# Third stage of a six-layer decoder kernel: the hop scores enter the memory scores as a product with the identity on TensorE in place of an addition on VectorE

## The chip, the cores and the metric

One core of one Trainium2 chip. The metric is the device time of one execution of the whole kernel in microseconds (us). All tensors are float32 unless a tile says otherwise.

## The reference, cut to what matters

The kernel computes two decoder layers on `x` (128 sequences of 64 positions, 128 wide): six sublayers, each followed by a residual sum and a layer norm. The change lies in the second sublayer, an mLSTM-like memory with 8 heads of 16, together with a term `k_hop` of relative positions:

```python
k_hop = jnp.einsum('bhvc,vmhc->bhvm', qh, pe)
qk = jnp.einsum('bhsd,bhtd->bhst', qh, k_scaled)
C = (qk + k_hop) * D
normalizer = jnp.maximum(jnp.abs(jnp.sum(C, axis=-1, keepdims=True)), jnp.exp(-max_log_D))
Cn = C / (normalizer + EPS)
h = Cn @ vh
```

`D` is the decay matrix, an exponential of gate sums less their row maximum.

## The kernel before

The work is cut into tiles of 128 tokens (2 sequences), `NT` = 64 tiles. The program has stages, one after the other: the first attention; the hop products (`k_hop`, written to DRAM as `hop_dram`, 512 values for each token); the **third stage**, which for each tile computes the memory sublayer and then the attention and the router logits of the first expert layer; then routing and experts, the second layer's attentions (here called stage five), and the last experts.

Every engine runs its own instruction list in order, and waits on semaphores by hand-written calls (`after(engine, signal.of(tile))`). In the third stage each engine's list is a loop over periods `i`. A period works on several tiles at once: the memory of tile `i+1` is scored and weighed, its heads of tile `i` are normed, and the attention of tiles `i-1` to `i-3` is at its different steps. The loop body holds 8 periods; 8 periods stand unrolled on each side of it. The order within a period is the order of the code. The places to know, with the line numbers of the profile:

- SyncE, `load_hops` (L574 to L579): loads `c_two` and then `hop_in` of tile `i+3`. It is released when the buffer's last reader, of tile `i+1`, is done.
- TensorE: L984 transposes the decayed scores (`probs`) of tile `i+1`; L911 weighs the attention's values; L995 weighs the memory's values; L1006 makes the memory scores of tile `i+2` in `scores_ps[:, 0]`; L1012 transposes `xn` of tile `i`. In the next period follow L936 and L925 (projections), L905 (transpose of attention weights, first half), L919 and L949 (output projection, after ScalarE's copy `o_T`), L953 and L954 (gate maxima), L959 to L972 (small products), L905 again, L883 and L896 (the next attention scores), then L984.
- VectorE: L1622 and L1624 (row maximum, difference) make the decay's logarithm, L1661 `cmax`, **L1664 adds the hop scores to the memory scores** and writes `probs`, L1668 adds a gate bias, L1616 to L1549 finish the head norm, and **L1677 multiplies `probs` by the decay**.
- ScalarE: L1289 copies `h_T`, L1270 is the attention's exponential, L1295 squares, L1282 copies values, L1274 copies the transposed weights, L1303 copies `o_T`, L1330 is the exponential of the decay, L1340 copies the transposed memory weights.

`ident` is a 128x128 float32 identity in `consts`.

Of the kernel before, what the change touches and what calls it, by code (L numbers as in the profile page):

```python
# [29 lines left out]
ALU = mybir.AluOpType  # L30
# [10 lines left out]
NR = 2  # L41
V = 4
U = 2
# [57 lines left out]
def build(nc, T, out):  # L101
# [6 lines left out]
    with ExitStack() as ctx:  # L108
# [24 lines left out]
        ident, ident16, causal16 = const("ident"), const16("ident16"), const16("causal16")  # L133
# [4 lines left out]
        scores_ps = ps("scores_ps", [P, U, NR, 512])  # L138
# [16 lines left out]
        turned, probs = both("turned", H * S), both("probs", H * S)  # L155
# [35 lines left out]
        c_in, c_two, hop_in = both("c_in", D), both("c_two", NB * D), both("hop_in", MH * S)  # L191
# [5 lines left out]
        g_diag, decay = both("g_diag", MH * S), both("decay", MH * S)  # L197
# [74 lines left out]
        zeroed = sem("constants_set")  # L272
# [22 lines left out]
        c_loaded = [sem(f"c_loaded{u}") for u in range(U)]  # L295
        x_loaded, RING = in_loaded + c_loaded, 16 * NT // UN
# [62 lines left out]
        def first(name, per=1):  # L359
            return Signal(sem(name), 0, per)  # L360

        def again(signal, per=1):
# [6 lines left out]
        m_spread, m_scored, m_v_ready, m_turned, m_copied, m_weighed = (  # L369
            first(k) for k in ("m_spread", "m_scored", "m_v_ready", "m_turned", "m_copied", "m_weighed"))  # L370
        m_shift, decayed, mixed, h_squared, m_rstd = (
            first("m_shift", 5), first("decayed", 2), first("mixed", 19), first("h_squared"), first("m_rstd", 4))
        xn_turned, xn_copied, f_roped, f_rotated, f_added, f_spread, f_values, f_v_copied = (
            first(k, 2 if k == "f_added" else 1) for k in ("xn_turned", "xn_copied", "f_roped", "f_rotated", "f_added", "f_spread",
                                                          "f_values", "f_v_copied"))
# [82 lines left out]
        def after(eng, *signals):  # L458

            counts = [n if isinstance(n, int) else eng.to_reg(n) for _, n in signals]  # L460
            for (signal, _), n in zip(signals, counts):
                if not isinstance(n, int) or n > 0:
                    eng.wait_ge(signal, n)
# [36 lines left out]
        def _(sp):  # L500
# [69 lines left out]
                sp.dma_start(c_in[u], tile_rows(c_flat, n)).then_inc(in_loaded[u], 16)  # L570

            def load_hops(n, u):
                after(sp, m_shift.of(n - 2, 4), m_v_ready.of(n - 2))
                two = c_flat[bass.ds(n * P, P), :].rearrange("(b t) d -> t b d", b=NB)  # L574
                for par in range(2):
                    sp.dma_start(c_two[u][S * par:S * par + S].rearrange("p (b d) -> p b d", b=NB), two)\
                      .then_inc(c_loaded[u], 16)
                sp.dma_start(hop_in[u], tile_rows(hop_dram, n)).then_inc(c_loaded[u], 16)
# [146 lines left out]
        def _(pe):  # L725
# [130 lines left out]
            with pe.Fori(0, S // U) as r:  # L856
# [6 lines left out]
                for u in range(U):  # L863
# [6 lines left out]
                    for g in range(NR):  # L870
                        last = pe.matmul(scores_ps[0:B, u, g, 0:4 * S], hx_T[u][64 * g:64 * g + 64, 0:B],
                                         hop_bd[u][64 * g:64 * g + 64, :], start=True, stop=True,
                                         skip_group_check=True)
# [57 lines left out]
            def period(i, j):  # L931
                u, j4 = j % U, j % 4
                if live(i - 1):
                    after(pe, xn_copied.of(i - 1), m_shift.of(i, 2), f_rotated.of(i - 2))
                    for k in range(4):
                        last = pe.matmul(heads_ps[:, P * k:P * k + P], f_w[:, k, :], h_T[1 - u], start=True, stop=True,  # L936
                                         skip_group_check=True)
# [13 lines left out]
                if live(i + 1):  # L951
# [3 lines left out]
                              start=False, stop=True).then_inc(gm_ready.sem, 1)  # L955
# [8 lines left out]
                if live(i + 7):  # L964
                    after(pe, xc_copied.of(i + 7))
                    for k, src in enumerate((xT_ring, cT_ring, cT_ring)):
                        last = pe.matmul(mix_ps[:, 0:16], src[(j + 7) % 8], g_w[:, k, :], start=(k == 0), stop=(k == 2),
                                         skip_group_check=True)
# [20 lines left out]
                if live(i + 1):  # L989
                    after(pe, m_copied.of(i + 1), m_v_ready.of(i + 1), gated.of(i + 7), block_done.of(i + 5) if j4 == 2 else gated.of(i + 7),  # L990
                          mixed.of(i, 5))
                    for g in range(4):
                        for b in range(NB):
# [4 lines left out]
                                             skip_group_check=True)  # L998
                    last.then_inc(m_weighed.sem, 1)
                if live(i + 2):  # L1000
                    after(pe, (zeroed, U + 1), m_spread.of(i + 2), m_shift.of(i + 1, 4), m_copied.of(i + 1))
                    keys = k_ring[u][:, 0:MH // NR * P].rearrange("p (h t) -> p h t", t=P)
                    for g in range(NR):
                        rows = slice(64 * g, 64 * g + 64)
                        for b in range(NB):
                            last = pe.matmul(scores_ps[S * b:S * b + S, 0, g, 0:256],  # L1006
                                             xT_ring[(j + 2) % 8][rows, S * b:S * b + S], keys[rows, :, S * b:S * b + S],
                                             start=True, stop=True, skip_group_check=True)
                    last.then_inc(m_scored.sem, 1)
                if live(i):  # L1010
                    after(pe, mixed.of(i), f_logits_copied.of(i - 4), f_v_copied.of(i - 1))
# [428 lines left out]
        def _(dve):  # L1440
# [186 lines left out]
            def period(i, j):  # L1627
# [29 lines left out]
                if live(i + 1):  # L1657
                    decay_logs(i + 1, 1 - u)
                    after(dve, block_done.of(i + 1 + 3 - (j + 1) % 4))
                    key_at, key_half = MH * ((j + 1) % 4), ((j + 1) // 4) % 2  # L1660
                    dve.tensor_tensor(cmax[1 - u], csum4[key_half][:, key_at:key_at + MH], row_max[0][:, 0:MH], ALU.add)\  # L1661
                       .then_inc(m_shift.sem, 1)
                    after(dve, m_scored.of(i + 1), m_turned.of(i), (c_loaded[1 - u], RING + 24 * (i + 1 - (1 - u)) + 48))
                    dve.tensor_tensor(probs[0][:, 0:512].rearrange("p (g n) -> p g n", g=NR), scores_ps[:, 0, :, 0:256],  # L1664
                                      hop_in[1 - u].rearrange("p (g n) -> p g n", g=NR), ALU.add).then_inc(m_shift.sem, 1)
                if live(i + 7):
                    after(dve, gates_ready.of(i + 7), block_done.of(i + 4) if j4 == 1 else gated.of(i + 6))
                    dve.tensor_tensor(gates4[:, 16 * ((j + 7) % 4):16 * ((j + 7) % 4) + 16], mix_ps[:, 0:16], g_row[:], ALU.add)\  # L1668
# [4 lines left out]
                    dve.tensor_tensor(z[u], z[u], xb_ring[j], ALU.add).then_inc(mixed.sem, 1)  # L1673
                    stats5(mixed, 11, 0, i, u, z[u])
                if live(i + 1):
                    after(dve, decayed.of(i + 1, 1), m_shift.of(i + 1, 4))
                    dve.tensor_tensor(probs[0][:, 0:512], probs[0][:, 0:512], decay[1 - u], ALU.mult).then_inc(m_shift.sem, 1)  # L1677
                if live(i - 3):
                    apply5(f_norm, 2, 1 - u, x_out[1 - u], y[1 - u], f_rstd.of(i - 3), h_turned.of(i - 5),
                           (xn_stored[1 - u], 16 * (i - 3 - (1 - u)) + 32))  # L1680
# [506 lines left out]
```

## Time and profile before

| | |
|---|---|
| Median of 3 runs | 4131.79 us (4114.9 to 4133.13) |
| Profiled execution | 4115.69 us, span of its instructions 4113.5 us |
| Busy share of the span | TensorE 69%, VectorE 59%, GpSimd 46%, ScalarE 39% |
| Third stage, busy of 1015 us | TensorE 802, VectorE 793, GpSimd 610, ScalarE 458 us |
| TensorE's granted clock | 0.855 over the span, 0.83 in the third stage |

The granted clock is the mean share of full speed over a stretch; at any moment the records show one of two levels, 1.2 GHz (0.5) or 2.4 GHz (1.0). A busy share alone does not tell what ends a period: for that the waits and the order of time must be read.

### The profile page before, as it was taken

How to read it: one execution, taken by the hardware profiler on the slowest of the kernel's cores; microseconds unless marked ns; L12 is line 12 of the kernel's file. 1: busy time of each engine (PE TensorE's matmuls, PEld its weight loads, DVE VectorE, ACT ScalarE, POOL GpSimd, SP SyncE). 2: the span in 40 equal slices, each digit the busy share in tenths (PEclk: the TensorE clock that was granted, in tenths of full speed). 3: DMA queues.
4: the chain of work that ended last, by engine and by line, in shares of the span. 5: the costliest groups of instructions: out<-in, count | busy, mean ns of one | idle time of the engine just before them, and what ended most of it. 6: DMA issues, size and time to landing. Idle time of an engine off the chain costs nothing.

```text
span 4113.5 us, 92034 instructions
## 1 busy us (share of the span) xinstructions
PE 2848.6 (69%) x27504; PEld 1910.9 (46%) x27505; DVE 2433.5 (59%) x7020; ACT 1603.5 (39%) x3994; POOL 1878.1 (46%) x2306
## 2 busy tenths in 40 slices
PE   3999999758777887774038878888888850166600
PEld 2666666435444555542026646666666630155500
DVE  2777777438887778886001137777777761144455
ACT  2666666324544444442013335555555520011100
POOL 4222222016665556662740036666666616511167
PEclk9999999968988779885569989999999975599855
DMA  2111111441111111110222211111111102211133
GB/s 54 41 40 40 39 38 42 150 131 42 46 47 41 47 40 47 40 40 20 77 72 68 78 36 30 27 29 28 27 27 28 27 11 64 67 54 56 54 83 87
DMA packets 282376, 207.13 MB, mean 50 GB/s; under 512 B 61730, under 2 KB 246455, under 8 KB 281904
## 3 DMA queue, kind: packets, MB, share of 16 engines
q1 hardware_dynamic: 262960, 164.88, 13.6%
q0 software_dynamic: 19200, 39.62, 3.5%
q8 instruction: 105, 1.72, 0.2%
q14 instruction: 111, 0.91, 0.1%
HBM read 114.99 MB, written 90.18 MB: 50 GB/s over the span
## 4 chain that ended last, share of the span: by engine, by line
issue 21%; PE 13%; POOL 11%; DVE 7%; POOLq 0%; DMA 0%; ACT 0%; DVEq 0%; ACTq 0%
PE scores_ps L1043 3%; POOL rows L2049 2%; POOL shared L2147 2%; POOL got L2094 2%; POOL norm_rstd L1993 2%; POOL shared L1997 1%; PE heads_ps L1050 1%; PE desk_ps L1050 1%; PE scores_ps L1159 1%; DVE row_max L1567 1%; PE scores_ps L1161 1%; PE heads_ps L1159 1%; PE desk_ps L1159 1%; DVE shared L1902 1%; POOL k_bd L1997 1%
## 5 line engine op out<-in xcount | busy, mean ns | idle before, releaser
L1993 POOL TENSOR_TENSOR norm_rstd<-norm_veps,minus_half 128x1 f32<-128x1 f32 x384 | 233.5, 608 | 509.8 <-DVE norm_veps L1549 509.8
L2049 POOL DMA_INDIRECT rows<-e_in,slot_put x256 | 249.0, 973 | 164.0 <-issue 107.4
L1274 ACT ACTIVATE turned<-scores_ps 128x512 f32<-128x512 f32 x384 | 227.7, 593 | 174.2 <-PE scores_ps L905 168.3
L1567 DVE TENSOR_REDUCE row_max<-scores_ps 128x8 f32<-128x512 f32 x384 | 262.2, 683 | 28.1 <-issue 13.8
L1270 ACT ACTIVATE probs<-probs 128x512 f32<-128x512 f32 x384 | 240.8, 627 | 91.6 <-DVE probs L1569 91.1
L1569 DVE TENSOR_TENSOR probs<-scores_ps,row_max 128x512 f32<-128x512 f32 x384 | 265.5, 691 | 13.2
L905 PE MATMUL scores_ps<-consts,probs 128*128 128x128 f32 x1536 | 250.8, 288 | 16.6 <-ACT probs L1270 12.7
L1202 ACT ACTIVATE probs<-probs 128x512 f32<-128x512 f32 x256 | 161.3, 630 | 136.6 <-DVE probs L1488 134.2
L1486 DVE TENSOR_REDUCE row_max<-scores_ps 128x8 f32<-128x512 f32 x256 | 174.9, 683 | 61.2 <-PE scores_ps L756 56.4
L905 PEld LDWEIGHTS scores_ps<-consts,probs 128*128 128x128 f32 x1536 | 183.9, 148 | 27.3 <-ACT probs L1270 18.3
L1902 DVE COPY shared<-turned_ps 128x256 f32<-128x256 f32 x72 | 30.5, 424 | 263.9 <-PE turned_ps L1151 263.9
L2137 POOL TENSOR_TENSOR o_rstd<-o_veps,minus_half 128x2 f32<-128x2 f32 x72 | 49.9, 693 | 293.7 <-DVE o_veps L1922 293.7
L1488 DVE TENSOR_TENSOR probs<-scores_ps,row_max 128x512 f32<-128x512 f32 x256 | 177.0, 691 | 8.8
L1985 POOL TENSOR_TENSOR shared<-k_raw,consts 128x1024 f32<-128x1024 f32 x32 | 60.7, 1897 | 239.1 <-issue 225.4
L1151 PE MATMUL turned_ps<-consts,shared 128*128 128x128 f32 x144 | 32.8, 316 | 196.3 <-issue 196.3
L1206 ACT ACTIVATE turned<-scores_ps 128x512 f32<-128x512 f32 x256 | 144.7, 595 | 61.5 <-PE scores_ps L765 61.5
L1985 POOL TENSOR_TENSOR k_bd<-k_raw,consts 128x1024 f32<-128x1024 f32 x32 | 60.7, 1897 | 232.4 <-issue 226.1
L1432 ACT ACTIVATE shared<-scores_ps,o_b,o_g 128x128 f32<-128x128 f32 x144 | 58.0, 453 | 276.0 <-PE scores_ps L1179 276.0
L1358 ACT ACTIVATE shared<-scores_ps,e_b 128x512 f32<-128x512 f32 x128 | 87.9, 687 | 195.8 <-PE scores_ps L1043 195.8
L911 PE MATMUL turned_ps<-v_bd,turned 128*64 128x18 f32 x4096 | 153.8, 219 | 12.7 <-ACT turned L1274 12.7
L765 PE MATMUL scores_ps<-consts,probs 128*128 128x128 f32 x1024 | 151.2, 280 | 16.1 <-ACT probs L1202 16.1
L911 PEld LDWEIGHTS turned_ps<-v_bd,turned 128*64 128x64 f32 x4096 | 140.9, 147 | 42.9 <-ACT turned L1274 25.6
(337 smaller groups left out, 8303.6 us busy)
## 6 DMA issues: line engine op xcount, KB each, us to landing
hop_dram<-shared SPq DMA_DIRECT2D x64, 256.0 KB, 2.1
hop_in<-hop_dram SPq DMA_DIRECT2D x64, 256.0 KB, 3.0
rows<-zero_rows SPq DMA_DIRECT2D x64, 144.0 KB, 1.9
shared<-rows SPq DMA_DIRECT2D x72, 128.0 KB, 2.1
moe<-shared SPq DMA_DIRECT2D x72, 128.0 KB, 1.9
rows<-zero_rows SPq DMA_DIRECT2D x64, 128.0 KB, 1.8
c_in<-in_ctx SPq DMA_DIRECT2D x128, 64.0 KB, 1.9
c_two<-in_ctx SPq DMA_DIRECT2D x128, 64.0 KB, 2.2
```

Source lines behind the costliest of these rows:

```text
L765: last = pe.transpose(scores_ps[:, a, g, P * k:P * k + P], probs[a][:, P * hp:P * hp + P], ident)
L905: last = pe.transpose(scores_ps[:, a, g, P * k:P * k + P], probs[a][:, P * hp:P * hp + P], ident)
L911: last = pe.matmul(heads_of[a][S * b:S * b + S, 18 * hp:18 * hp + 18], turned[a][:, P * hp + S * b:P * hp + S * b + S], v[:, 36 * hp + 18 ...
L1202: act.activation(half, half, ACT.Exp, scale=SCALE).then_inc(exp_ready[a], 1)
L1270: act.activation(half, half, ACT.Exp, scale=scale).then_inc(at.exped.sem, 1)
L1274: act.activation(turned[a][:, 512 * g:512 * g + 512], scores_ps[:, a, g, :], ACT.Identity)\
L1486: dve.tensor_reduce(best, sc, AX, ALU.max).then_inc(sub_ready[a], 1)
L1488: dve.tensor_tensor(probs[a][:, 512 * g:512 * g + 512].rearrange("p (h t) -> p h t", t=S), sc, best.unsqueeze(2).broadcast_to([P, 8, S]), ...
L1567: dve.tensor_reduce(best, sc, AX, ALU.max).then_inc(at.shift.sem, 1)
L1569: dve.tensor_tensor(probs[a][:, 512 * g:512 * g + 512].rearrange("p (h t) -> p h t", t=S), sc, best.unsqueeze(2).broadcast_to([P, 8, S]), ...
L1993: pool.tensor_tensor(n_rstd[:, k, u, :], n_veps[:, k, u, :], minus_half[:, 0:1], ALU.pow).then_inc(sig.sem, 1)
L2049: pool.indirect_dma_start(out=rows, out_offset=bass.IndirectOffsetOnAxis(ap=slot_put[:, c, U * n + i:U * n + i + 1], axis=0), in_=put_rows ...
```

## The change

VectorE's addition L1664 is gone. TensorE first writes the hop scores into the PSUM banks as a product of the identity with `hop_in` (two products of 128x256, one for each bank), and the four score products, which began a bank before (`start=True`), now accumulate onto it. VectorE's multiplication by the decay reads the sum from PSUM. The signal `m_shift` has 4 steps for a tile in place of 5, and the load of the next `hop_in` is released by `m_scored` in place of `m_shift`.

```diff
-            first("m_shift", 5), first("decayed", 2), first("mixed", 19), first("h_squared"), first("m_rstd", 4))
+            first("m_shift", 4), first("decayed", 2), first("mixed", 19), first("h_squared"), first("m_rstd", 4))
...
             def load_hops(n, u):
-                after(sp, m_shift.of(n - 2, 4), m_v_ready.of(n - 2))
+                after(sp, m_scored.of(n - 2), m_v_ready.of(n - 2))
...
                 if live(i + 2):
-                    after(pe, (zeroed, U + 1), m_spread.of(i + 2), m_shift.of(i + 1, 4), m_copied.of(i + 1))
+                    after(pe, m_copied.of(i + 1), m_shift.of(i + 1), (c_loaded[u], RING + 24 * (i + 2 - u) + 48))
+                    for g in range(NR):
+                        pe.matmul(scores_ps[:, 0, g, 0:256], ident, hop_in[u][:, 256 * g:256 * g + 256], start=True, stop=False,
+                                  skip_group_check=True)
+                    after(pe, (zeroed, U + 1), m_spread.of(i + 2))
...
-                                             start=True, stop=True, skip_group_check=True)
+                                             start=False, stop=True, skip_group_check=True)
...
-                    after(dve, m_scored.of(i + 1), m_turned.of(i), (c_loaded[1 - u], RING + 24 * (i + 1 - (1 - u)) + 48))
-                    dve.tensor_tensor(probs[0][:, 0:512].rearrange("p (g n) -> p g n", g=NR), scores_ps[:, 0, :, 0:256],
-                                      hop_in[1 - u].rearrange("p (g n) -> p g n", g=NR), ALU.add).then_inc(m_shift.sem, 1)
...
-                    after(dve, decayed.of(i + 1, 1), m_shift.of(i + 1, 4))
-                    dve.tensor_tensor(probs[0][:, 0:512], probs[0][:, 0:512], decay[1 - u], ALU.mult).then_inc(m_shift.sem, 1)
+                    after(dve, decayed.of(i + 1, 1), m_scored.of(i + 1), m_turned.of(i))
+                    dve.tensor_tensor(probs[0][:, 0:512].rearrange("p (g n) -> p g n", g=NR), scores_ps[:, 0, :, 0:256],
+                                      decay[1 - u].rearrange("p (g n) -> p g n", g=NR), ALU.mult).then_inc(m_shift.sem, 1)
```

TensorE's list at the end of a period of the loop, with the semaphores that each row waits for; before:

```order
L995 MATMUL turned_ps<-m_vbd,turned 64x34 x7
L1006 MATMUL scores_ps<-k_bd,e_T 64x256 [waits m_shift,m_copied,m_spread,constants_set]
L1006 MATMUL scores_ps<-k_bd,e_T 64x256 x3
L1012 MATMUL desk_ps<-consts,xn 128x128 [waits f_v_copied,mixed]
L936 MATMUL heads_ps<-h_T,ffn_attn_w 128x128 [waits f_rotated,m_shift,xn_copied]
```

and of the change, at the same place (`e_T` is the ring of transposed tokens, `k_bd` the spread keys; L1003 is the new product, L1010 and L1016 are the former L1006 and L1012):

```order
L995 MATMUL turned_ps<-m_vbd,turned 64x34 x7
L1003 MATMUL scores_ps<-hop_in,consts 128x256 [waits c_loaded1,m_shift,m_copied]
L1003 MATMUL scores_ps<-hop_in,consts 128x256
L1010 MATMUL scores_ps<-k_bd,e_T 64x256 [waits m_spread,constants_set]
L1010 MATMUL scores_ps<-k_bd,e_T 64x256 x3
L1016 MATMUL desk_ps<-consts,xn 128x128 [waits f_v_copied,mixed]
```

Two full-width products stand between the memory's weighing and its scores, ahead of the transpose of `xn`; nothing else of TensorE's list moved.

VectorE's list from the decay's logarithm to the multiplication, before:

```order
L1624 TENSOR_TENSOR decay<-heads_ps,row_max 128x512 [waits m_shift]
L1661 TENSOR_TENSOR cmax<-csum,row_max 128x8 [waits block_done]
L1664 TENSOR_TENSOR probs<-scores_ps,hop_in 128x512 [waits c_loaded1,m_turned,m_scored]
L1668 TENSOR_TENSOR gates<-turned_ps,gate_bias 128x16 [waits gated,gates_ready]
L1616 TENSOR_TENSOR z<-xb,h_rstd 128x128 [waits m_rstd]
L1673 TENSOR_TENSOR z<-z,r_gate 128x128 [waits xb_added,mixed]
L1545 BN_STATS norm_stat<-z 128x6 [waits mixed]
L1547 BN_AGGR norm_mv<-norm_stat 128x2 [waits mixed,weights_turned]
L1549 TENSOR_SCALAR norm_veps<-norm_mv 128x1 [waits mixed]
L1677 TENSOR_TENSOR probs<-probs,decay 128x512 [waits m_shift,decayed]
```

and of the change (all lines below the edit stand 4 or 1 higher):

```order
L1628 TENSOR_TENSOR decay<-heads_ps,row_max 128x512 [waits m_shift]
L1665 TENSOR_TENSOR cmax<-csum,row_max 128x8 [waits block_done]
L1669 TENSOR_TENSOR gates<-turned_ps,gate_bias 128x16 [waits gated,gates_ready]
L1620 TENSOR_TENSOR z<-xb,h_rstd 128x128 [waits m_rstd]
L1674 TENSOR_TENSOR z<-z,r_gate 128x128 [waits xb_added,mixed]
L1549 BN_STATS norm_stat<-z 128x6 [waits mixed]
L1551 BN_AGGR norm_mv<-norm_stat 128x2 [waits mixed,weights_turned]
L1553 TENSOR_SCALAR norm_veps<-norm_mv 128x1 [waits mixed]
L1678 TENSOR_TENSOR probs<-scores_ps,decay 128x512 [waits m_turned,m_scored,decayed]
```

The addition's row is gone, and its waits for the scores and the buffer stand at the multiplication; the rest keeps its order.

## Rows read from the trace of the kernel before

**Rows 1.** Stretches of time (from:to us, length): busy time by engine, clock, DMA.
```profile
core 0: us, PE busy (x) PEld busy (x) DVE busy (x) ACT busy (x) POOL busy (x), PEclk, DMA share, GB/s
885.00:1900.00 1015.00, 802.08 (x7114) 502.17 (x7113) 793.17 (x2509) 457.73 (x1197) 610.11 (x758) 0.83 0.15 42
1692.41:1706.58 14.17, 10.44 (x116) 6.87 (x112) 12.30 (x39) 6.52 (x18) 9.77 (x12) 0.98 0.17 48
1706.58:1720.86 14.28, 11.85 (x112) 7.07 (x104) 12.39 (x39) 6.54 (x18) 9.77 (x12) 0.86 0.18 47
1702.50:1706.00 3.50, 2.38 (x17) 1.56 (x15) 3.36 (x10) 2.68 (x8) 2.76 (x3) 1.00 0.00 0
1706.20:1709.40 3.20, 3.20 (x18) 1.26 (x20) 2.23 (x8) 0.23 (x1) 1.45 (x2) 0.50 0.59 156
1740.20:1743.60 3.40, 1.72 (x19) 1.35 (x18) 3.19 (x16) 2.69 (x8) 2.23 (x6) 1.00 0.00 0
1743.80:1747.00 3.20, 3.20 (x8) 1.59 (x8) 2.10 (x7) 0.30 (x1) 3.20 (x2) 0.50 0.00 0
1364.92:1384.46 19.54, 17.34 (x112) 11.38 (x104) 12.36 (x38) 6.34 (x18) 10.31 (x13) 0.50 0.17 42
2430.00:3340.00 910.00, 812.33 (x9010) 548.89 (x9008) 704.53 (x1955) 508.24 (x1332) 568.86 (x752) 0.97 0.10 27
```

**Rows 2.** The multiplication (L1677) and the addition (L1664): durations, first and last start.
```profile
L1677 DVE TENSOR_TENSOR probs<-probs,decay x64: 691/693/711, 898.7 to 1871.8; 128x512 f32<-128x512 f32 x64
L1664 DVE TENSOR_TENSOR probs<-scores_ps,hop_in x64: 676/682/687, 897.2 to 1869.8; 128x512 f32<-128x512 f32 x64
```

**Rows 3.** Timeline of VectorE in a tile at full clock: start us, length us.
```profile
1702.74 0.69 DVE L1622 TENSOR_REDUCE row_max<-heads_ps 128x8 f32<-128x512 f32 x1
...
1704.30 0.68 DVE L1664 TENSOR_TENSOR probs<-scores_ps,hop_in 128x512 f32<-128x512 f32 x1
1704.90 0.16 DVE L1668 TENSOR_TENSOR gates<-turned_ps,gate_bias 128x16 f32<-128x16 f32 x1
```

**Rows 4.** Timeline of TensorE in the same tile, in brackets its idle time and releaser.
```profile
1693.16 0.66 PE L984 MATMUL scores_ps<-consts,probs 128*128 128x128 f32 x4
...
1695.86 0.33 PE L1012 MATMUL desk_ps<-consts,xn 128*128 128x128 f32 x1
...
1698.21 0.66 PE L905 MATMUL scores_ps<-consts,probs 128*128 128x128 f32 x4
...
1700.90 0.49 PE L949 MATMUL turned_ps<-ffn_attn_w,o_T 128*128 128x128 f32 x2 [1.93 <-ACT o_T L1303]
1701.23 1.02 PE L953 MATMUL heads_ps<-g_diag,consts 128*128 128x512 f32 x2
1702.09 0.38 PE L954 MATMUL heads_ps<-consts 128*128 128x512 bf16 x1
...
1704.22 0.66 PE L905 MATMUL scores_ps<-consts,probs 128*128 128x128 f32 x4
```

**Rows 5.** Timeline of ScalarE in the same tile.
```profile
1699.29 0.31 ACT L1295 ACTIVATE h_sq<-h_mid 128x128 f32<-128x128 f32 x1 [1.55 <-DVE h_mid L1605]
...
1700.09 0.60 ACT L1274 ACTIVATE turned<-scores_ps 128x512 f32<-128x512 f32 x1
...
1704.92 0.60 ACT L1274 ACTIVATE turned<-scores_ps 128x512 f32<-128x512 f32 x1 [0.33 <-PE scores_ps L905]
```

**Rows 6.** Timeline of TensorE two tiles later, at full clock.
```profile
1732.86 0.66 PE L905 MATMUL scores_ps<-consts,probs 128*128 128x128 f32 x4
...
1735.89 0.66 PE L984 MATMUL scores_ps<-consts,probs 128*128 128x128 f32 x4
```

**Rows 7.** Timeline of ScalarE in a tile with a table load.
```profile
1424.91 1.28 ACT L1270 ACT_TABLE_LOAD   x1
```

**Rows 8.** Waits of TensorE in the third stage: us, times, longest.
```profile
PE heads_ps L936 <- issue: 16.0, 5, 3.7
```

**Rows 9.** Groups of TensorE in stage five: busy us, mean ns, idle before.
```profile
L888 PE MATMUL scores_ps<-fm,consts 128*128 128x512 f32 x256 | 125.9, 614 | 0.0
```

## The prediction

> **What bounds the kernel now.** I read the stretches first. The third stage takes 1015 of 4113.5 us, with TensorE busy 802 and VectorE 793 us, and a granted clock of 0.83 [rows 1]. The multiplication starts 64 times between 898.7 and 1871.8 us [rows 2], so a tile takes 973.1/63 = 15.45 us. No tile is the mean tile, though. At a clock of 0.98 a tile takes 14.17 us with VectorE busy 12.30; in the next TensorE is busy 1.41 us more (11.85 against 10.44), at a clock of 0.86, and the tile takes only 0.11 us more; at 1.2 GHz throughout a tile takes 19.54 us [rows 1]. So at full clock VectorE's list ends the tile and TensorE has slack, and at half clock TensorE ends it.
>
> Where the slack sits, the timelines show. TensorE's longest wait in the full-clock tile is 1.93 us at L949, for ScalarE's `o_T` [rows 4]; but ScalarE itself sat 1.55 us until VectorE's `h_mid` [rows 5]. VectorE thus holds ScalarE, and ScalarE holds TensorE.
>
> TensorE's own loop, without that hold, sums up as follows. From L949 (1700.90) to the second L905 (1704.22) 3.32 us [rows 4]; from there to the next L984 3.03 us (1732.86 to 1735.89) [rows 6]; from L984 (1693.16) to L1012 (1695.86) 2.70; from L1012 to the first L905 (1698.21) 2.35 [rows 4]. The way from L905 through ScalarE to L949: L905 to its copy L1274 0.70 (1704.22 to 1704.92), and from that copy to L949 0.81 (1700.09 to 1700.90) [rows 4, 5]. Together 12.91 us, 1.26 below 14.17.
>
> **The change, part by part.**
>
> *VectorE's addition.* 64 of 682 ns fall away [rows 2]. What the list gives back is the step from its start to the next start, 1704.90 - 1704.30 = 0.60 us [rows 3]. VectorE's loop goes from 14.17 to 13.57. The decay product now reads PSUM and SBUF in place of SBUF twice; the addition had just such operands and took 682 ns against 693 [rows 2], so it costs nothing more. Its new wait, for the scores, is for a product of the period before.
>
> *TensorE's product.* No row shows 128x256 in float32 at full width. L953 with 512 columns takes 1702.09 - 1701.23 = 0.86 us until the next product starts [rows 4], and the new pair has 512 columns together. The other bound is stage five's float32 product of this kind: 614 ns for each of its 256 records, two records for 512 columns, 1.23 us if nothing of their overlap counts [rows 9]. The low end cannot be nothing, since TensorE's list is in order and the product stands ahead of L1012. I take 0.86, from the same stage and from start to start; at half clock twice that, 1.72.
>
> What is queued behind it: the memory scores, L1012, and through ScalarE's `h_T` all of the next period. Nothing hides it but the 1.26 us of slack, and VectorE's shorter list takes 0.60 of that away. TensorE's loop becomes 12.91 + 0.86 = 13.77 us, above VectorE's 13.57. TensorE takes over as the bound at either clock. At full clock a tile goes from 14.17 to 13.77.
>
> *Waits and loads.* The product waits for `hop_in` of tile `i+2`, which VectorE needed a period later. But its load is issued in the period before, and its release moves from the addition to ScalarE's copy of the values, which comes earlier. I cost it at nothing; if it came late, it would be TensorE that waits.
>
> *What else is in a tile.* In each fourth tile (`j4 == 1` in the code, for the logarithm of the gates) ScalarE loads a table for 1.28 us ahead of the exponential that L905 waits for [rows 7]. VectorE's hold hides it now. Later it lies on the loop by something between 0 and 1.28; I take 0.6, which is 0.15 for each tile. At 5 loop boundaries TensorE stands 16.0 us [rows 8], 0.25 for each of 63 tiles; it stays. The loop is then 13.77 + 0.15 + 0.25 = 14.17 us.
>
> *The clock.* This decides the sign. A tile at half clock has 19.54 - 12.91 = 6.63 us more than TensorE's loop, so of each us at 1.2 GHz 0.34 us are lost; with the product it is (6.63 + 0.86)/(19.54 + 1.72) = 0.35. If s is the share of time at half clock, a tile takes P = loop/(1 - 0.35 s). Checked on the kernel before: clock 0.83 is s = 0.34, (12.91 + 0.40)/(1 - 0.34 x 0.34) = 15.05 against 15.45 measured; the missing 0.40 is VectorE's hold in the full-clock tiles. I add 0.1 for what is left of such holds.
>
> What brings the clock down? There are two kinds of fall. At 1743.8 it is 0.50 after a stretch with TensorE busy 1.72 of 3.40 us, at the wait for `o_T`; at 1706.2 it is 0.50 after 2.38 of 3.50 us, with the narrow gate products and the waits for ScalarE [rows 1]. The first kind should nearly go: the product pushes TensorE's list toward `o_T`, so the 1.93 us of waiting becomes about 1.93 - 0.86 = 1.07. The second kind stays, since nothing is added between L954 and L896. Each remaining fall costs time at once, for lack of slack. Stage five, with two 128x512 float32 products in each tile, runs with TensorE busy 812 of 910 us at 0.97 [rows 1, 9]; the third stage would come to about (10.44 + 0.86)/13.77 = 82% in a full-clock tile, against 74% now. I take half of today's share, s = 0.16 (clock 0.92), between today's 0.34 and stage five's 0.06.
>
> **The sum.** P = 14.17/(1 - 0.35 x 0.16) + 0.1 = 15.11 us, 0.34 less than 15.45; over 63 tiles -21 us. No other stage changes. From the profiled execution, 4115.69 (span 4113.5), that gives 4094. The median is 4131.79 and the lowest of its runs 4114.9, so the profile lies at the low end; I count from the middle of the two, 4124, and get 4103.
>
> The Trainium skill ("TensorE: Matmul & The Clock Gate", on clock oscillation in real kernels and on why this matters) says that the clock falls when TensorE stands idle for long between bursts, and that short gaps leave it up. The trace does not agree: in the tile ahead of 1706.2 the longest gap of TensorE was 1.93 us, and the clock fell. By that rule only the loop boundaries would bring it down, and the product, which shortens none of them, would leave it as it is; that is rival 1.
>
> **The rivals.**
>
> 1. *Clock as it is (slower).* s stays 0.34: P = 14.17/(1 - 0.35 x 0.34) + 0.1 = 16.18, +0.73 x 63 = +46 us, 4170. For it speaks that falls of the second kind keep their place, and that tiles at half clock become longer by 1.72. Against it, that the product adds work ahead of the other kind. The sign turns where P = 15.45, at s = 0.22, a clock of 0.89. Chance 0.2.
> 2. *Clock as in stage five.* s = 0.06: P = 14.57, -55 us, 4069. For it speaks the busy share of 82%; against it the boundaries and the second kind. Chance 0.2.
> 3. *The saving and the product cancel.* s between 0.20 and 0.24, or the product at 1.23 in place of 0.86 with s = 0.16 (P + 0.39, +4 us): 4117 to 4132. For it speaks that 0.60 leaves the engine that will no longer be the bound. Chance 0.15.
> 4. My forecast, s from 0.09 to 0.20, 4080 to 4117. Chance 0.45.
>
> **How the numbers follow.** A measurement of this kernel tells about 0.5%, 21 us, from no change. Of the forecast's 0.45 a little over half is faster by more than that, 0.25; with rival 2 that is 0.45. The rest of it and rival 3 are the same, 0.35. Rival 1 is slower, 0.2. The range reaches from stage five's clock at the low runs, 4060, to nearly all of rival 1, 4165.
>
> **What would show it.** Of the profile after: the third stage's clock (0.92; below 0.89 the change loses); L1003 at 0.86 us from its first start to L1010's at full clock; tiles at full clock at 13.8 us, with TensorE's wait at L949 near 1 us in place of 1.93; hardly any wait of TensorE for `hop_in`. Falls of the clock at `o_T` should be rare. If full-clock tiles stay at 14.17, VectorE's hold is elsewhere than I think; if L949 still waits 1.9 us, so is the slack.

## The result and the profile after

| | before | with the change |
|---|---|---|
| Median (range, runs) | 4115.43 us (4105.47 to 4133.13, 10) | 4098.26 us (4084.05 to 4112.38, 10) |
| Ratio, 95% interval | | 0.9956 (0.9938 to 0.9973) |
| Profiled execution (span) | 4115.69 us (4113.5) | 4112.38 us (4110.4) |
| Full-clock tile, mean tile | 14.17, 15.45 us | 13.87, 15.21 us |

The change saves 0.44%, some 17 us. That is within the 0.5% that was to be called no change, though the interval does not reach 1. The profiled execution of the change is the slowest of its ten, so its mean tile is at the high end.

The multiplication's instances in the changed kernel (durations in ns, first and last start, who waited) give the mean tile, (1860.8 - 902.4)/63 = 15.21 us, where [rows 2] gave 15.45:

```profile
L1678 DVE TENSOR_TENSOR probs<-scores_ps,decay x64: 690/691/693, 902.4 to 1860.8; 128x512 f32<-128x512 f32 x64
```

The stretches of the changed kernel, with the columns of [rows 1]: the whole stage, two tiles at full clock (the second with the table load), a tile mostly at half clock, and two stretches around a fall of the clock:

```profile
885.00:1900.00 1015.00, 832.42 (x7422) 531.70 (x7422) 757.17 (x2456) 458.54 (x1205) 591.85 (x761) 0.88 0.15 42
1035.06:1048.93 13.87, 11.44 (x117) 7.45 (x116) 11.84 (x41) 6.52 (x20) 9.29 (x13) 1.00 0.17 50
1048.93:1063.55 14.62, 11.95 (x123) 7.93 (x126) 11.92 (x41) 9.36 (x23) 9.01 (x12) 1.00 0.17 47
1090.98:1111.77 20.79, 18.59 (x117) 11.71 (x116) 12.13 (x41) 6.41 (x20) 9.34 (x13) 0.59 0.14 39
1087.50:1091.00 3.50, 2.38 (x16) 1.50 (x14) 2.90 (x11) 2.77 (x8) 2.93 (x4) 1.00 0.55 151
1091.60:1094.80 3.20, 3.20 (x34) 1.88 (x28) 2.57 (x12) 0.60 (x1) 1.12 (x2) 0.50 0.04 12
```

TensorE's busy time rose by 30 us and VectorE's fell by 36. TensorE is now busy 832 of 1015 us at 0.88, against 802 at 0.83. The last two rows are the second kind of fall, as the prediction calls it: TensorE busy 2.38 of 3.50 us ahead of it, to the hundredth what [rows 1] showed before.

TensorE's timeline in the full-clock tile, in the place of [rows 4], with two rows of the tile's end behind it:

```profile
1036.12 0.65 PE L984 MATMUL scores_ps<-consts,probs 128*128 128x128 f32 x4
...
1038.23 1.13 PE L1003 MATMUL scores_ps<-hop_in,consts 128*128 128x256 f32 x4
1039.29 0.66 PE L1010 MATMUL scores_ps<-k_bd,e_T 64*64 64x256 f32 x8
1039.89 0.33 PE L1016 MATMUL desk_ps<-consts,xn 128*128 128x128 f32 x1
1040.76 1.16 PE L936 MATMUL heads_ps<-h_T,ffn_attn_w 128*128 128x128 f32 x8 [0.55 <-ACT h_T L1293]
...
1042.23 0.66 PE L905 MATMUL scores_ps<-consts,probs 128*128 128x128 f32 x4
...
1043.77 0.49 PE L949 MATMUL turned_ps<-ffn_attn_w,o_T 128*128 128x128 f32 x2 [0.77 <-ACT o_T L1307]
...
1047.09 0.66 PE L905 MATMUL scores_ps<-consts,probs 128*128 128x128 f32 x4
...
1049.99 0.66 PE L984 MATMUL scores_ps<-consts,probs 128*128 128x128 f32 x4
```

and the same loop's part on ScalarE, beside [rows 5]:

```profile
1041.78 0.31 ACT L1299 ACTIVATE h_sq<-h_mid 128x128 f32<-128x128 f32 x1 [0.56 <-DVE h_mid L1609]
...
1042.95 0.60 ACT L1278 ACTIVATE turned<-scores_ps 128x512 f32<-128x512 f32 x1
```

The product begins without a wait for its load. The wait at L949 is 0.77 us where it was 1.93, and ScalarE's wait for `h_mid` 0.56 where it was 1.55. The tile can be laid out in the prediction's pieces (the forecast in brackets): L984 to L1016 3.77 us (2.70 + 0.86), to L905 2.34 (2.35), to ScalarE's copy 0.72 (0.70), to L949 0.82 (0.81), to the second L905 3.32 (3.32), to the next L984 2.90 (3.03). Such pieces always add up to the tile, here 13.87 us; what they tell is where it differs from the forecast, at the product and in the last piece. What ends the tile is told by the waits. Followed back from the multiplication at 1048.93 us, the way goes over VectorE's wait of 0.35 us for ScalarE's `decay`, then over TensorE's waits for ScalarE (L967 0.42, L949 0.77, L936 0.55) and ScalarE's for TensorE in turn, down to L1016; no wait on it is for VectorE. In the kernel before, the same way back from the multiplication at 1706.58 us stays on VectorE, but for GpSimd's power of the norm. So TensorE's list with its ways through ScalarE ends the tile, as forecast; that it has no slack left is shown by e3.

What was not forecast stands on GpSimd and VectorE. These are GpSimd's rows in the full-clock tile of the kernel before, with VectorE's rows at the same time:

```profile
1692.45 1.05 POOL L1993 TENSOR_TENSOR norm_rstd<-norm_veps,minus_half 128x1 f32<-128x1 f32 x1 [1.36 <-DVE norm_veps L1549]
```
```profile
1692.41 0.69 DVE L1677 TENSOR_TENSOR probs<-probs,decay 128x512 f32<-128x512 f32 x1
1693.02 0.34 DVE L1553 TENSOR_SCALAR x_out<-y,norm_mv,norm_rstd 128x128 f32<-128x128 f32 x1
1693.54 0.35 DVE L1553 TENSOR_SCALAR r_tmp<-z,norm_mv,norm_rstd 128x128 f32<-128x128 f32 x1 [0.18 <-POOL norm_rstd L1993]
```

and these of the changed kernel:

```profile
1034.79 0.54 POOL L1995 TENSOR_TENSOR norm_rstd<-norm_veps,minus_half 128x1 f32<-128x1 f32 x1 [0.57 <-DVE norm_veps L1553]
```
```profile
1035.06 0.69 DVE L1678 TENSOR_TENSOR probs<-scores_ps,decay 128x512 f32<-128x512 f32 x1 [0.35 <-ACT decay L1334]
1035.67 0.34 DVE L1557 TENSOR_SCALAR x_out<-y,norm_mv,norm_rstd 128x128 f32<-128x128 f32 x1
1035.92 0.34 DVE L1557 TENSOR_SCALAR r_tmp<-z,norm_mv,norm_rstd 128x128 f32<-128x128 f32 x1
```

GpSimd's small power of the norm took 1.05 us beside a multiplication that read two SBUF operands, and 0.54 when the multiplication read PSUM. `r_tmp` came 0.52 us after `x_out` before, 0.25 after. Here the multiplication also starts later against GpSimd's row; only a run with the addition kept (e8, below) separates the two.

### The profile page after: what moved, and what is told of

It reads as the page before. It is cut to its first block, busy times and chain, and to the rows that moved or that the text cites. A ratio compares the mean times of both kernels' runs of the same rounds, so it can differ in the third digit from the quotient of the medians.

```text
span 4110.4 us, 92550 instructions
## 1 busy us (share of the span) xinstructions
PE 2877.3 (70%) x27760; PEld 1936.0 (47%) x27761; DVE 2394.2 (58%) x6956; ACT 1599.7 (39%) x3994; POOL 1858.3 (45%) x2306
## 4 chain that ended last, share of the span: by engine, by line
issue 22%; POOL 13%; PE 12%; DVE 4%; POOLq 1%; DMA 0%; ACT 0%; DVEq 0%; ACTq 0%; SPq 0%
PE scores_ps L1047 3%; POOL rows L2051 2%; POOL k_bd L1999 2%; POOL got L2096 2%; POOL shared L2149 2%; POOL shared L1999 2%; POOL norm_rstd L1995 1%; PE desk_ps L1054 1%; PE heads_ps L1054 1%; PE scores_ps L1163 1%; PE scores_ps L1165 1%; PE desk_ps L1163 1%; PE heads_ps L1163 1%; DVE shared L1904 1%; DVE e_T L1817 1%
## 5 line engine op out<-in xcount | busy, mean ns | idle before, releaser
L1995 POOL TENSOR_TENSOR norm_rstd<-norm_veps,minus_half 128x1 f32<-128x1 f32 x384 | 211.8, 552 | 483.3 <-DVE norm_veps L1553 483.3
L905 PE MATMUL scores_ps<-consts,probs 128*128 128x128 f32 x1536 | 247.6, 285 | 13.8 <-ACT probs L1274 12.9
L905 PEld LDWEIGHTS scores_ps<-consts,probs 128*128 128x128 f32 x1536 | 178.8, 145 | 24.4 <-ACT probs L1274 18.5
L2096 POOL DMA_INDIRECT got<-moe,got_at x128 | 127.7, 997 | 72.1 <-POOL got_at L2092 50.8
```

The lines of the kernel that those rows point to most:

```text
L905: last = pe.transpose(scores_ps[:, a, g, P * k:P * k + P], probs[a][:, P * hp:P * hp + P], ident)
L1995: pool.tensor_tensor(n_rstd[:, k, u, :], n_veps[:, k, u, :], minus_half[:, 0:1], ALU.pow).then_inc(sig.sem, 1)
L2096: pool.indirect_dma_start(out=got[u][:, D * k:D * k + D], out_offset=None, in_=moe0, in_offset=bass.IndirectOffsetOnAxis(ap=got_at[u][:, k ...
```

## The experiments

The theory tested: two loops, and the longer ends a full-clock tile. VectorE's is 14.17 us before; TensorE's is 12.91 us by the prediction, and longer by the product. Upon that comes a loss by the clock. Rivals are that the saving alone is worth nothing (TensorE bound already), that the operand's place does all, and that the clock or the load's release does it. A tile reaches from one start of VectorE's multiplication by the decay to the next. Full-clock tiles below are medians of the tiles at a granted clock of at least 0.98; the clock is the mean granted clock from the first to the last of the 64 multiplications.

| run | median us (range, runs) | ratio (95%) | full-clock tile | mean tile | clock |
|---|---|---|---|---|---|
| before | 4115.43 | 1 | 14.17 | 15.45 | 0.83 |
| change | 4098.26 | 0.9956 (0.9938 to 0.9973) | 13.87 | 15.21 | 0.90 |
| e1_product_only | 4117.64 (4103.98 to 4134.17, 12) | 0.9995 (0.9978 to 1.0012) | 14.16 | 15.32 | 0.91 |
| e2_no_hops | 4058.45 (4046.0 to 4064.46, 5) | 0.9831 (0.981 to 0.9851) | 13.38 | 14.52 | 0.89 |
| e3_product_twice | 4150.34 (4140.84 to 4157.7, 6) | 1.0083 (1.0055 to 1.0112) | 14.73 | 15.89 | 0.92 |
| e4_product_late | 4045.2 (4032.89 to 4047.06, 5) | 0.98 (0.9778 to 0.9821) | 13.39 | 14.17 | 0.92 |
| e5_filled_waits | 4046.54 (4042.25 to 4052.9, 5) | 0.9816 (0.9796 to 0.9835) | 13.87 | 14.22 | 0.97 |
| e6_late_and_filled | 4020.62 (4010.93 to 4024.07, 5) | 0.9769 (0.9739 to 0.9798) | 13.39 | 13.80 | 0.96 |
| e7_loads_late | 4092.81 (4074.17 to 4120.31, 12) | 0.995 (0.9926 to 0.9974) | 13.87 | 14.70 | 0.93 |
| e8_sum_in_psum | 4094.56 (4078.65 to 4117.73, 12) | 0.9959 (0.9941 to 0.9977) | 13.90 | 14.74 | 0.90 |

The kernel before had a median of 4121.69 us (17 runs) beside e1, e2, e4 and e5, and of 4117.36 (22 runs) beside e3, e6, e7 and e8. The profiled executions of e7 and e8 lie near the low end of their runs (spans 4076.1 and 4076.3), so their mean tiles are low and their clocks high for their medians; the full-clock tile does not depend on that.

### e1: the product without the saving

```diff
 (before)
...
+                    for g in range(NR):
+                        pe.matmul(scores_ps[:, 0, g, 0:256], ident, hop_in[u][:, 256 * g:256 * g + 256], start=True, stop=True,
+                                  skip_group_check=True)
```

The addition on VectorE stays; the product waits for its load as in the change, and its result is overwritten by the scores.

> The kernel before, with VectorE's addition kept, and with the change's two 128x256 products added at the same place on TensorE; their result is overwritten by the score products, so they are work without use. My theory (VectorE ends a full-clock tile at 14.17 us; TensorE's loop, 12.91 us and now 13.97 with the product at the 1.06 us measured, fits below it; the denser list keeps the clock up): full-clock tiles of 14.2 us, a third-stage clock of 0.88 to 0.90 as in the change, a mean tile of 15.3 to 15.5, and a time within 0.3% of the kernel before. Rival A, the whole gain is the clock and the shorter VectorE list gives nothing: as fast as the change, 17 us below before. Rival B, the higher clock is a bystander and the product is a plain cost of 1.06 us or more in each tile that TensorE ends: a third-stage clock of 0.83, 40 to 60 us above before.

Time and full-clock tile are those of before, 14.16 against 14.17, although TensorE has the whole product more to do. So TensorE had slack for it at full clock. The clock rose from 0.83 to 0.91, in every execution (0.866 to 0.877 over the whole kernel, against 0.852 to 0.860 before), and the time did not fall. At half clock there was no such slack: the three longest tiles of e1 take 20.3 to 20.5 us at a clock of 0.58, where one at 0.50 throughout took 19.54 before [rows 1]. That the product took back there what the better clock gave is the likely reason; no run separates the two.

### e2: the saving without the product

```diff
 (the change)
-                    for g in range(NR):
-                        pe.matmul(scores_ps[:, 0, g, 0:256], ident, hop_in[u][:, 256 * g:256 * g + 256], start=True, stop=False,
-                                  skip_group_check=True)
...
-                                             start=False, stop=True, skip_group_check=True)
+                                             start=True, stop=True, skip_group_check=True)
```

The hop scores are left out of the computation.

> The change without its product: the hop scores are left out of the computation altogether, neither added on VectorE nor on TensorE. This is the saving alone. My theory: full-clock tiles of 13.6 to 13.7 us (VectorE's 14.17 less 0.60), but the clock stays at 0.83 or goes lower, since both kinds of falls stay; a mean tile of 15.0 to 15.1 us, 20 to 30 us below the kernel before. Rival A (the clock is everything): no faster than before. Rival B (the saving is everything, the clock nothing): 0.60 us for each of 63 tiles, 38 us below before.

The saving alone is worth 63 us, about twice and more what was expected, and the clock did not stay but rose to 0.89. The full-clock tile is 13.38, below the 13.57 of VectorE's loop in the prediction. The change, which adds the product to this kernel, is longer by 0.49 us a tile at full clock and by 0.69 in the mean; by the medians (4098.26 - 4058.45) it gives back 40 us of the 63, by the ratios (0.9956 - 0.9831) 51.

What ends this tile is not one engine. Three rows of the full-clock tile that starts at 1078.25 us, from the timelines of ScalarE, TensorE and VectorE:

```profile
1084.87 0.31 ACT L1296 ACTIVATE h_sq<-h_mid 128x128 f32<-128x128 f32 x1 [1.51 <-DVE h_mid L1606]
1086.48 0.49 PE L949 MATMUL turned_ps<-ffn_attn_w,o_T 128*128 128x128 f32 x2 [1.35 <-ACT o_T L1304]
1091.64 0.69 DVE L1675 TENSOR_TENSOR probs<-scores_ps,decay 128x512 f32<-128x512 f32 x1 [0.29 <-ACT decay L1331]
```

VectorE still releases ScalarE and through it TensorE, but its multiplication now waits 0.29 us for ScalarE's `decay`, which stands behind TensorE's second L905. The way from `h_mid` (1084.54) over L949 and back takes 7.10 us; VectorE's own list took 7.62 there before (1698.96 to 1706.58) and is 0.60 shorter now, which comes to 7.02.

### e3: the product twice

```diff
 (the change)
-                    for g in range(NR):
+                    for g in range(2 * NR):
+                        g = g % NR
```

> The change with its two products made twice (the second pair writes the same values over the first). My theory (in the change TensorE's loop ends every tile): full-clock tiles of 13.87 + 0.9 to 1.1 = 14.8 to 14.9 us, at a third-stage clock of 0.90 to 0.95, since TensorE is denser; a mean tile of 15.8 to 16.1 against 15.21, 40 to 55 us above the change. Rival (the clock pays for the product): at most 10 us above the change.

The second pair of products costs 14.73 - 13.87 = 0.86 us of a full-clock tile, and 52 us in all. The chain that has no slack for it is TensorE's. The four products begin 1.92 us before the scores:

```profile
966.16 1.99 PE L1004 MATMUL scores_ps<-hop_in,consts 128*128 128x256 f32 x8
968.08 0.66 PE L1011 MATMUL scores_ps<-k_bd,e_T 64*64 64x256 f32 x8
```

So a pair is 0.86 us, the value that the prediction took, and 0.20 come once at this place, whatever the number of pairs.

### e4: the product in another place

```diff
 (the change)
...
+                                             start=True, stop=False, skip_group_check=True)
                 if live(i):
...
                     pe.transpose(desk_ps[:, 0:P], xn[u], ident).then_inc(xn_turned.sem, 1)
+                if live(i + 2):
+                    for g in range(NR):
+                        last = pe.matmul(scores_ps[:, 0, g, 0:256], ident, hop_in[u][:, 256 * g:256 * g + 256], start=False, stop=True,
+                                         skip_group_check=True)
+                    last.then_inc(m_scored.sem, 1)
```

The product ahead of the scores is gone. The scores begin the bank and the identity product is added to them, behind the transpose of `xn`, where TensorE waits 0.55 us for ScalarE's `h_T` in the change.

> The change with the two products moved behind the transpose of xn, so that they run while TensorE waits 0.55 us for ScalarE's h_T; the score products now open the bank and the hop products accumulate onto them. My theory: the product's 1.06 us on TensorE's loop shrinks to about 0.5, the full-clock tile goes from 13.87 to about 13.65, where VectorE's list and ScalarE's decay exponential end it, with the clock at 0.88 to 0.92; 10 to 20 us below the change. Rival: TensorE's order makes no difference because another engine sets 13.87 us: as fast as the change.

It gains more than expected: 2.0% against before, and the full-clock tile is that of e2, 13.39, with the product in it. TensorE's timeline in such a tile:

```profile
970.82 0.33 PE L1012 MATMUL desk_ps<-consts,xn 128*128 128x128 f32 x1
970.99 1.03 PE L1015 MATMUL scores_ps<-hop_in,consts 128*128 128x256 f32 x4
971.85 1.05 PE L936 MATMUL heads_ps<-h_T,ffn_attn_w 128*128 128x128 f32 x8
...
975.29 0.49 PE L949 MATMUL turned_ps<-ffn_attn_w,o_T 128*128 128x128 f32 x2 [1.30 <-ACT o_T L1308]
```

The wait for `h_T` is filled. The transpose to L936 takes 1.03 us where it took 0.87 in the change, so 0.86 us of product lengthen TensorE's list by 0.16. The wait at L949 is back at 1.30, so TensorE has slack again, and as in e2 the multiplication waits for `decay` (0.28 us). By the medians e4 is 13 us faster than e2, which lacks the product (the intervals of the ratios just touch), with a clock of 0.92 against 0.89 at the same full-clock tile.

### e5: fillers in two of TensorE's waits

```diff
 (the change)
+                    if live(i - 2):
+                        after(pe, a3.shift.of(i - 2))
+                        pe.matmul(scores_ps[:, 1, 1, 0:128], ident, consts[:, 0:128], start=True, stop=True, skip_group_check=True)
                     after(pe, xc_copied.of(i + 7))
...
+                    after(pe, f_logits_copied.of(i - 4), f_v_copied.of(i - 1))
+                    pe.matmul(desk_ps[:, 256:512], ident, consts[:, 0:256], start=True, stop=True, skip_group_check=True)
                     after(pe, a3.copied.of(i - 2))
```

The two products are read by nobody. They stand between L954 and L896, where the second kind of fall begins: one before L967, one before L883.

> The change with two filler products without use in the waits of the second kind: 128x128 columns of float32 before the gate products wait for ScalarE's copy e_out (0.42 us idle), and 128x256 before the next attention scores wait for ScalarE's copy of the transposed weights (0.69 us idle). They add about 0.2 and 0.45 us of streaming, hidden in the waits. My theory (the falls that are left come after this light stretch): they become rare, the third stage's clock goes to 0.93 or more, the mean tile from 15.21 to 14.3 to 14.8 us, 25 to 55 us below the change. Rival (the falls have to do with something else, the clock stays at 0.88): no gain, or up to 0.3 us for each tile lost, 0 to 20 us above the change.

The full-clock tile is unchanged at 13.87, 55 of the 63 tiles now run at full clock, against 36 in the change (46 in e7, the same but for the release of a load), and the kernel is 52 us faster than the change. Over the whole kernel every execution of e5 has a clock of 0.884 or more, and none of the change or of e7 one above 0.880. Stretches of e5 (columns as above), the stage and one tile:

```profile
902.00:1797.60 895.60, 764.66 (x7360) 502.19 (x7364) 726.87 (x2379) 441.46 (x1161) 573.11 (x735) 0.97 0.16 46
968.89:982.75 13.86, 12.09 (x121) 7.99 (x120) 11.83 (x40) 6.51 (x20) 9.29 (x13) 1.00 0.19 49
```

The stage of the change, from 902.4 to 1860.8 us, had TensorE busy 790.14 us at 0.90. TensorE does 0.65 us more work in each full-clock tile (12.09 against 11.44), and still the mean tile is 0.99 us shorter. The clock falls 7 times in the stage, where it fell 26 times in the change, and no fall is left that comes behind the wait at L883. The gain is the clock's alone.

### e6: e4 and e5 together

The edits of e4 and e5 in one kernel.

> Both helps together: the products behind the transpose of xn (4045 us by itself) and the filler products in the waits ahead of the gate products and the next scores (4047 us by itself). My theory (one shortens TensorE's loop to below VectorE's list, the other keeps the clock up; they add in part): full-clock tiles of 13.4 to 13.5 us, a third-stage clock of 0.94 or more, a mean tile of 13.7 to 13.9, 4015 to 4030 us. Rival (both only take away the same falls of the clock): 4040 to 4050 us, no better than either.

The two gains add up for the most part. At 0.9769 of before this is the fastest version measured: 52 of 63 tiles at full clock, which takes 13.39 us for a tile.

### e7: the loads released as before

```diff
 (the change)
-                after(sp, m_scored.of(n - 2), m_v_ready.of(n - 2))
+                after(sp, m_shift.of(n - 2), m_v_ready.of(n - 2))
```

> The change with the release of the hop buffer's load put back from the scores' signal to VectorE's last step of the tile that used it (one wait on SyncE, about 3 us later in a tile). My theory (the load has a whole tile of time either way): the change's time, within 0.2%, and no wait of TensorE for hop_in. Rival (the earlier load is part of the gain): 5 to 20 us above the change.

The ratio is that of the change within the intervals, and the full-clock tile is the same. The release of the load has no part in the result.

### e8: the place of the operand alone

```diff
 (before)
-                    dve.tensor_tensor(probs[0][:, 0:512].rearrange("p (g n) -> p g n", g=NR), scores_ps[:, 0, :, 0:256],
+                    dve.tensor_tensor(scores_ps[:, 0, :, 0:256], scores_ps[:, 0, :, 0:256],
                                       hop_in[1 - u].rearrange("p (g n) -> p g n", g=NR), ALU.add).then_inc(m_shift.sem, 1)
...
-                    dve.tensor_tensor(probs[0][:, 0:512], probs[0][:, 0:512], decay[1 - u], ALU.mult).then_inc(m_shift.sem, 1)
+                    dve.tensor_tensor(probs[0][:, 0:512].rearrange("p (g n) -> p g n", g=NR), scores_ps[:, 0, :, 0:256],
+                                      decay[1 - u].rearrange("p (g n) -> p g n", g=NR), ALU.mult).then_inc(m_shift.sem, 1)
```

VectorE still adds, but leaves the sum in PSUM, and the multiplication reads it there. TensorE gets nothing.

> The kernel before with both VectorE instructions kept, but the addition writes its sum back to PSUM and the multiplication by the decay reads it there, so that the multiplication no longer has two operands in SBUF. The profiles so far show GpSimd's small power operation for the norm at 1.05 us beside the old multiplication and 0.54 us beside the new one, and the saving alone gave 0.79 us in a full-clock tile where the list gives back 0.60. Theory C, the operands' place is worth the other 0.19: GpSimd's operation at 0.54 us in the whole third stage, full-clock tiles of 13.98 us, 10 to 25 us below the kernel before. Rival: the 0.19 us comes from VectorE's shorter list, and the operands' place is nothing: 14.17 us and a time within 0.2% of before.

This edit alone gives as much as the whole change: 0.9959, and a full-clock tile of 13.90. GpSimd's power of the norm in 900 to 1860 us (busy, mean ns, idle before), first of the kernel before, then of e8:

```profile
L1993 POOL TENSOR_TENSOR norm_rstd<-norm_veps,minus_half 128x1 f32<-128x1 f32 x183 | 120.6, 659 | 210.4 <-DVE norm_veps L1549 210.4
```
```profile
L1994 POOL TENSOR_TENSOR norm_rstd<-norm_veps,minus_half 128x1 f32<-128x1 f32 x190 | 103.1, 543 | 211.3 <-DVE norm_veps L1549 211.2
```

and GpSimd and VectorE in a full-clock tile of e8, with the same 0.04 us from the multiplication to the power as before:

```profile
1056.52 0.54 POOL L1994 TENSOR_TENSOR norm_rstd<-norm_veps,minus_half 128x1 f32<-128x1 f32 x1 [1.35 <-DVE norm_veps L1549]
```
```profile
1056.48 0.69 DVE L1677 TENSOR_TENSOR probs<-scores_ps,decay 128x512 f32<-128x512 f32 x1
1057.09 0.34 DVE L1553 TENSOR_SCALAR x_out<-y,norm_mv,norm_rstd 128x128 f32<-128x128 f32 x1
1057.35 0.34 DVE L1553 TENSOR_SCALAR r_tmp<-z,norm_mv,norm_rstd 128x128 f32<-128x128 f32 x1
```

The multiplication itself still takes 0.69 us, and the addition into PSUM 686 ns where it took 682; `r_tmp` follows `x_out` 0.26 us later in place of 0.52, and 0.27 us leave the tile. Every other step of VectorE's list in the two tiles agrees within 0.01 us. The mean of the norm's power is 685 ns in e1, where the multiplication reads SBUF twice, and 540 to 546 in every kernel where it reads PSUM. The Trainium skill ("SBUF — State Buffer", on the two separate sides of SBUF) says that a VectorE operation with two SBUF inputs and a GpSimd operation that reads SBUF take one shared pair of ports in turn, the one blocking the other for its whole length. The trace agrees that the power is held up: started 0.04 us behind a multiplication of 0.69 us it takes 1.05 us, against 0.54 where the multiplication reads PSUM.

## Why the prediction came out right

The forecast was 4103 us, and the median is 4098.26. Its mechanism for the full-clock tile holds in the runs. That the number is so near is in part luck: it counted from 4124 us, where the ten runs of the kernel before have a median of 4115.43, 8.6 us lower, and it took off 21 us where 17 came. One term, put at nothing, was wrong, but it lies in VectorE's loop, which is not the longer one in the change, and so did not reach the forecast.

**VectorE holds ScalarE, ScalarE holds TensorE, so TensorE has slack.** Shown by e1: a whole product more, and the same full-clock tile.

**"So it costs nothing more"**, said of the decay product that reads PSUM, is the step that failed. The operation's own duration did stay, 691 ns, but the price of an operation is also what it does to the engine beside it. Out of SBUF twice it held up GpSimd's power of the norm, for whose result VectorE then waited. Without that VectorE's loop loses 0.27 us more (e8). It should go from 14.17 to 14.17 - 0.60 - 0.27 = 13.30, and is at most 13.38 (e2, e4). The predicted 13.57 was too high, and the saving alone was worth 63 us (e2), not the 20 to 30 expected then.

**TensorE's loop becomes the bound, 12.91 + 0.86 = 13.77 us.** Shown by e3, and measured at 13.87. The product's place costs 0.20 more than the 0.86. The way from the second L905 to L984, taken as 3.03 us from [rows 6], is 2.90 when nothing of VectorE is late. Without the product the loop is thus 13.87 - 1.06 = 12.81 us.

With these, the longer of the two loops gives the full-clock tile of each kernel but e2 and e4: before 14.17 (VectorE), e1 14.16 (VectorE, over TensorE's 13.87), e8 13.90 (VectorE), the change 13.87 (TensorE), e3 14.73 (TensorE). In e2 and e4, 13.38 and 13.39, a third loop that the prediction does not have is the longest: from VectorE through ScalarE to TensorE and back, 0.08 us above VectorE's own 13.30 (7.10 against 7.02, under e2).

**Tables and boundaries, 0.15 and 0.25.** A table tile takes 14.62 us and the next one 13.56, together 0.44 over two plain tiles, 0.11 for each of four. TensorE stood for 10.7 us at 4 boundaries in 900 to 1860 us, 2.7 for each against 3.2 before [rows 8].

**The clock.** Half of today's share at 1.2 GHz was foreseen (0.16, clock 0.92); the profile shows 0.90 over the stage, a share of 0.21, inside rival 3's 0.20 to 0.24. By the clock's records it fell 39 times in the stage before and 26 times in the change. The wait for `o_T` is TensorE's longest in the 3.5 us ahead of 10 of the 39 falls and of none of the 26, as said; 4 of the 26 come at loop boundaries. Those behind the stretch between L954 and L896 stayed (in 16 and in 20 the wait at L883 is the longest), and e5 shows that it is the light stretch there: two products in it, and 52 us are gained. That is the 55 us that rival 2 gave to a clock as in stage five, without the change having it. How much of the rise is the product's is not settled, since the clock rose without it too (e2, 0.89) and with it alone (e1, 0.91).

**The mean.** 15.11 us was forecast, 15.21 measured in an execution at the high end, so -15 us there and -17 in the medians against -21. The chances had more on a gain beyond 0.5% (0.45) than on no such change (0.35), which is what came. Rival 1 (clock unchanged, +46) is refuted by 0.90. Rival 3 (saving and product cancel) is the nearest miss: of 63 us the product does take some 40 to 50 back, but the whole is still a gain.

## What to carry to other kernels

Price an operation that moves from one engine to another by the loop that ends the period on each, since e1 added a product for nothing and e3 paid for the same product in full. Then put it where its new engine waits anyway, which was worth 53 us here (e4 against the change), and look whether an operand in PSUM in place of SBUF frees GpSimd. Where TensorE's clock falls after stretches of small products and short waits, idle time filled with products that nobody reads can be worth more than the change itself (e5). In e1, where VectorE ends the full-clock tile, a better clock brought nothing in all; whether fillers in waits would gain there was not tried.

## What the runs showed of the hardware beside that

A pair of 128x256 float32 products takes 0.86 us from start to start (e3, e4), as one of 128x512 does [rows 4], but 1.06 us where it stands between the products with 34 columns and those of 64x256 (the change). Where these 0.20 us come from was not settled.

The clock fell after a stretch with TensorE busy 2.38 of 3.50 us and no wait above 0.69 us in it, and stayed up when 0.65 us of products a tile were put into such stretches. The trace does not agree with the Trainium skill's rule of long idle gaps, cited in the prediction. The skill also says ("TensorE: Matmul & The Clock Gate", on a second way in which the clock fails) that frequent short idle spells between groups of products can make the clock swing, and the trace agrees with that.
